# Packing causal attention blocks: nine full steps a unit in place of twelve steps of mixed width

## The diff under test

The 12 blocks of a unit go into nine steps (`BLOCKS` is now a list of lists): the blocks of 384 and 128 columns of the same queries share a bank, and the two blocks of 256 columns (one of each half of the queries) share another (`MIXED` is the number of that step). Every step is then 512 columns wide, with one exponential of 512 columns for each head. The values of the second block of the mixed step are added one step later (`value_blocks`), at the start of the second half of the queries. The maxima get 18 items of a full bank in place of 20 items of several widths (kinds A, B, E and F); where a bank holds two different tiles of queries, VectorE takes its maximum in two instructions. Steps with two diagonal blocks get two GpSimd selects. `LEAD` goes from 16 to 12, and the task tables of the body and of the last batch are made anew for 36 slots in place of 48. The loads of one group of stacks are issued at slot 2 in place of slot 3.

```diff
 GROUPS, GH = 4, 4
-STEPS = 12
+STEPS = 9
+MIXED = 2
 CH = 512
 PARTS = 3
 MROW = PARTS * D
 SIDE = 64
-LEAD = 16
+LEAD = 12
 NST, NRING, NSET = 3, 4, 3
 STACK_LOADS = 12
...
 NEG = -3.0e38
 
 
-BLOCKS = [(0, 0), (0, 2), (0, 3), (0, 1), (1, 0), (1, 1), (1, 6), (1, 2), (1, 4), (1, 7), (1, 5), (1, 3)]
-DIAG_ORDER = (2, 3, 9, 11, 4, 1, 8, 6, 7, 10, 5, 0)
-def width(n):
-    qc, kb = BLOCKS[n]
+BLOCKS = [[(0, 0)], [(0, 1), (0, 3)], [(0, 2), (1, 6)], [(1, 4)], [(1, 5), (1, 7)], [(1, 0)], [(1, 1)], [(1, 2)], [(1, 3)]]
+ITEMS = ('BF', 'EA', 'FF', 'FF', 'AE', 'AF', 'EA', 'EF', 'BF')
+def width(qc, kb):
     return (qc + 1) * CH - max(qc * CH, kb * P)
 
 
-def is_diag(n):
-    qc, kb = BLOCKS[n]
-    return kb >= 4 * qc
-def diag_item(s):
-    s = DIAG_ORDER[s]
-    if s in (0, 1):
-        return s, 0, P * (s + 1), (0, 1)
-    if s < 6:
-        return 2 + (s - 2) // 2, 0, P * (3 + (s - 2) // 2), ((s - 2) % 2,)
-    if s in (6, 7):
-        return s - 2, CH, P * (s - 5), (0, 1)
-    return 6 + (s - 8) // 2, CH, P * (3 + (s - 8) // 2), ((s - 8) % 2,)
-FULL = (1, 2, 3, 4, 7, 8, 9, 11)
-def full_item(s):
-    k = FULL.index(s)
-    return 4 + k // 2, k % 2
+def placed(n):
+    found, at = [], 0
+    for qc, kb in BLOCKS[n]:
+        found.append((qc, kb, at))
+        at += width(qc, kb)
+    assert at == CH
+    return found
+def diagonals(n):
+    return [at for qc, kb, at in placed(n) if kb >= 4 * qc]
+def value_blocks(n):
+    return [(n, k) for k in range(len(BLOCKS[n])) if (n, k) != (MIXED, 1)] + [(MIXED, 1)] * (n == MIXED + 1)
+def item_segments():
+    rest = {k: [(c, p) for c in range(2) for p in range(2)] for k in "AE"}
+    rest["B"] = [(c, None) for c in range(2)]
+    rest["F"] = [(t, p) for t in range(4, TT) for p in range(2)]
+    found = {}
+    for n, kinds in enumerate(ITEMS):
+        for half, kind in enumerate(kinds):
+            c, p = rest[kind].pop(0)
+            found[n, half] = {"A": [(4 * c + 2, c * CH, 3 * P, p), (4 * c, c * CH, P, p)],
+                              "B": [(4 * c + 1, c * CH, 2 * P, k) for k in range(2)],
+                              "E": [(4 * c + 3, c * CH, 4 * P, p)],
+                              "F": [(c, 0, CH, p)]}[kind]
+    assert not any(rest.values())
+    return found
+SEGMENTS = item_segments()
 
...
 TASKS = {
-    0: [("DN", 1, 2)],
-    1: [("DN", 1, 3), ("FT", 1)],
-    2: [("UPG", 0, 0), ("UPG", 0, 1), ("FT", 0)],
-    4: [("LNS", 0), ("UPU", 0, 0), ("FP", 0)],
-    5: [("UPU", 0, 1), ("V", 0, 1), ("XC", 0), ("LNS", 1), ("LNS", 2)],
...
+    1: [("UPG", 0, 1), ("XC", 0)],
+    2: [("V", 0, 1), ("YT", 3, 1), ("FT", 1)],
+    3: [("DN", 1, 3), ("XC", 1)],
+    4: [("UPU", 0, 0), ("LNS", 0), ("LNS", 1)],
+    5: [("UPU", 0, 1), ("V", 1, 1), ("LNS", 2), ("LNS", 3)],
+    6: [("V", 1, 0), ("FP", 0), ("LNR",)],
...
+    34: [("QK", 1, 0, 1), ("MT", 0), ("YT", 3, 0), ("YT", 2, 1)],
+    35: [("V", 0, 0), ("DN", 1, 1)],
 }
 SLOTS = GROUPS * STEPS
...
@@ -140,27 +147,28 @@
 
 
 def maxima_at(kind, slot, half):
-    return [("MX", slot, half)] if has_max(kind, slot) and names_of(kind, ("MX", slot, half)) else []
+    return [("MX", slot, half)] if has_max(kind, slot) else []
 
...
@@ -225,8 +233,7 @@
 def names_of(kind, t):
 
     if t[0] == "MX":
-        s = max_of(kind, 0, t[1])[2]
-        return (0, 1) if t[2] == 0 or s in FULL else ()
+        return (0, 1)
     return () if t[0] in ("LNS", "LNR", "LNA", "XC") else ("",)
 
...
-def diag_count(N_unit, n):
-    return 2 * GH * N_unit + sum(is_diag(m) for m in range(n + 1))
+def diag_count(unit, n):
+    each = [len(diagonals(m)) for m in range(STEPS)]
+    return unit * sum(each) + sum(each[:n + 1])
 
...
@@ -742,36 +750,38 @@
 
             def scores(i, g, n, p):
 
-                qc, kb = BLOCKS[n]
-                w = width(n)
                 if n == 0 and p == 0:
 
                     pe.wait_ge(mrow_in[g], 16 * GH * (i + 1))
                     if (g, i) == (0, 0):
                         pe.wait_ge(kc_in, 32)
-                q0 = (qc + 1) * CH - w
-                for a in range(2):
-                    index = GH * (STEPS * (4 * i + g) + n) + 2 * p + a
-                    wait(pe, exp_done, index - NST + 1)
-                    rows = slice(SIDE * a, SIDE * a + MROW + 2)
-                    nc.tensor.matmul(st[:, (GH * n + 2 * p + a) % NST, 0:w], k_st[rows, g, p, kb * P:(kb + 1) * P],
-                                     q_st[rows, g, p, q0:q0 + w], start=True, stop=True).then_inc(st_ready, 1)
+                for qc, kb, at in placed(n):
+                    w = width(qc, kb)
+                    q0 = (qc + 1) * CH - w
+                    for a in range(2):
+                        index = GH * (STEPS * (4 * i + g) + n) + 2 * p + a
+                        if at == 0:
+                            wait(pe, exp_done, index - NST + 1)
+                        rows = slice(SIDE * a, SIDE * a + MROW + 2)
+                        mm = nc.tensor.matmul(st[:, (GH * n + 2 * p + a) % NST, at:at + w],
+                                              k_st[rows, g, p, kb * P:(kb + 1) * P],
+                                              q_st[rows, g, p, q0:q0 + w], start=True, stop=True)
+                        if at + w == CH:
+                            mm.then_inc(st_ready, 1)
 
             def maxima(kind, i, slot, half):
 
                 _, g, s = max_of(kind, i, slot)
                 t_ring = ("MX", slot, half)
-                if half == 0:
-                    t, k0, w, heads = diag_item(s)
-                    if s == 0 and (kind, g) != ("pro", 0):
-                        batch_of = 0 if kind == "pro" else i + (slot + LEAD) // SLOTS
-                        pe.wait_ge(stack_in[g], 16 * STACK_LOADS * (batch_of + (g > 0)))
-                else:
-                    t, p = full_item(s)
-                    k0, w, heads = 0, CH, (p,)
-                for k, p in enumerate(heads):
+                found = SEGMENTS[s, half]
+                diag = [k0 + w == (t + 1) * P for t, k0, w, _ in found]
+                if (s, half) == (0, 0) and (kind, g) != ("pro", 0):
+                    batch_of = 0 if kind == "pro" else i + (slot + LEAD) // SLOTS
+                    pe.wait_ge(stack_in[g], 16 * STACK_LOADS * (batch_of + (g > 0)))
+                at = 0
+                for k, (t, k0, w, p) in enumerate(found):
                     for a in range(2):
                         if k == 0:
                             dst, ready = take(kind, i, t_ring, a)
@@ -779,39 +789,45 @@
                             b = bank(kind, t_ring, a)
                             dst, ready = ring[:, b, :], ring_ready[b]
                         rows = slice(SIDE * a, SIDE * a + MROW)
-                        mm = nc.tensor.matmul(dst[:, k * w:(k + 1) * w], q_st[rows, g, p, t * P:(t + 1) * P],
-                                              k_st[rows, g, p, k0:k0 + w], start=k == 0, stop=half == 1)
-                        if half == 1:
+                        mm = nc.tensor.matmul(dst[:, at:at + w], q_st[rows, g, p, t * P:(t + 1) * P],
+                                              k_st[rows, g, p, k0:k0 + w], start=k == 0, stop=not diag[0])
+                        if not diag[0]:
                             mm.then_inc(ready, 1)
-                if half == 0:
-                    n = len(heads)
+                    at += w
+                if diag[0]:
+                    n = len(found)
+                    pitch = found[-1][2]
                     for h in range(2):
                         keys = P - 64 * h
                         for a in range(2):
                             b = bank(kind, t_ring, a)
                             rows = slice(SIDE * a, SIDE * a + 64)
-                            mm = nc.tensor.matmul(ring[:, b, 0:n * w].rearrange("p (s w) -> p s w", s=n)[:, :, w - keys:w],
-                                                  ident64[rows, h, :], tri[rows, 0:n, 0:keys], start=False, stop=h == 1)
+                            tail = ring[:, b, CH - n * pitch:CH].rearrange("p (s w) -> p s w", s=n)[:, :, pitch - keys:pitch]
+                            mm = nc.tensor.matmul(tail, ident64[rows, h, :], tri[rows, 0:n, 0:keys], start=False, stop=h == 1)
                             if h == 1:
                                 mm.then_inc(ring_ready[b], 1)
 
...
 
-                qc, kb = BLOCKS[n]
-                w = width(n)
-                if is_diag(n):
-                    pe.wait_ge(tri_done, diag_count(4 * i + g, n))
+                unit = 4 * i + g
+                if diagonals(n):
+                    pe.wait_ge(tri_done, diag_count(unit, n))
                 else:
 
-                    pe.wait_ge(exp_done, GH * (STEPS * (4 * i + g) + n + 1))
-                if n in (0, 4):
-                    wait(pe, acc_out, 2 * (4 * i + g) + qc)
-                for j in range(GH):
-                    mm = nc.tensor.matmul(acc[32 * j:32 * j + D + 1, CH - w:CH], v_pad[:, kb, GH * g + j, :],
```

(128 more changed lines are left out.)

## The computation

```python
x = L0_attn_x                      # (8, 1024, 256)
xn = _layernorm(x)
# s = attention
qkv = xn @ W_attn + b_attn         # 16 heads of 16, q and k get the rotary turn
att = softmax(where(causal, q @ k.T / sqrt(16), -inf))
s = (att @ v) @ W_proj + b_proj
# feed-forward, int weights / 127, hidden size 768
h = silu(xn @ wg.T) * (xn @ wu.T)
g = silu(h @ wd.T)
return x + s * g
```

## Where the time went without the edit

| what | before |
|---|---|
| time, median of 3 runs | 1310.66 us (1308.68 to 1311.75) |
| profiled execution: time, span | 1310.76 us, 1309.0 us |
| TensorE busy | 1253.6 us, 96% |
| VectorE busy | 1007.0 us, 77% |
| ScalarE busy | 973.5 us, 74% |
| GpSimd busy | 697.3 us, 53% |
| chain that ended last | TensorE 90%, ScalarE 5%, VectorE 3% |
| exponential of 512 / 384 / 256 / 128 columns | 597 / 491 / 385 / 271 ns |
| maximum over 512 / 384 columns | 682 / 549 ns |
| start of one 512-column matmul to the next of its group | 0.21 to 0.22 us |
| start of a pair of 512-column maxima matmuls to the start of the values behind it (507.33 to 507.64) | 0.31 us |
| one mask of GpSimd over four heads | 0.64 us |
| two 512-column score matmuls (one on each half of the rows) to the next work | 0.23 us |

### Profiler output for the unedited kernel

One profiled execution on the slowest core, in us unless ns is written; L12 is line 12 of the kernel. 1 busy time (PEld: TensorE's weight loads), 2 busy tenths in 40 slices (PEclk: granted clock), 3 DMA queues, 4 the chain that ended last, 5 costly groups with the idle time before them and its releaser, 6 DMA issues.

```text
span 1309.0 us, 30884 instructions
## 1 busy us (share of the span) xinstructions
PE 1253.6 (96%) x11580; PEld 565.5 (43%) x11580; DVE 1007.0 (77%) x1970; ACT 973.5 (74%) x2120; POOL 697.3 (53%) x859
## 2 busy tenths in 40 slices
PE   3789999999999999999999999999999999999986
PEld 2334444444344443544444443444435444444433
DVE  6678788887888878887888878888788878878712
ACT  4458777787878878787877878788787878778763
POOL 4437343674528735485436745287354854364552
PEclk9989999999999999999999999999999999999989
DMA  4130012302041030301223020410303012220101
GB/s 150 58 114 3 34 51 65 99 1 77 24 130 35 2 99 28 112 26 43 58 69 96 2 84 16 131 34 3 98 32 108 25 43 58 73 60 2 34 1 49
DMA packets 55657, 72.71 MB, mean 56 GB/s; under 512 B 8330, under 2 KB 34384, under 8 KB 55508
## 3 DMA queue, kind: packets, MB, share of 16 engines
q1 hardware_dynamic: 55496, 70.73, 17.5%
q10 hardware_dynamic: 12, 0.01, 0.0%
HBM read 44.96 MB, written 25.17 MB: 54 GB/s over the span
## 4 chain that ended last, share of the span: by engine, by line
PE 90%; ACT 5%; DVE 3%; issue 1%; POOL 1%; POOLq 0%; DVEq 0%; ACTq 0%
PE ring L820 35%; PE acc L812 21%; PE st L758 15%; PE ring L782 9%; PE ring L793 3%; PE ring L893 3%; ACT pexp L1022 2%; PE ring L929 1%; PE ring L830 1%; PE ring L908 1%; DVE mx_a L1181 1%; ACT parts L1061 1%; ACT th L1076 0%; ACT ynT L1087 0%; DVE ln L1211 0%
## 5 line engine op out<-in xcount | busy, mean ns | idle before, releaser
L1022 ACT ACTIVATE pexp<-st 128x512 f32<-128x512 f32 (+3 forms) x1536 | 662.9, 490 | 93.7 <-PE st L758 80.3
L1181 DVE TENSOR_REDUCE mx_a<-ring 128x1 f32<-128x512 f32 (+3 forms) x896 | 533.0, 644 | 84.3 <-PE ring L793 50.0
L1473 POOL TENSOR_SCALAR_AFFINE_SELECT pexp<-pexp 128x512 f32<-128x512 f32 x256 | 163.1, 637 | 451.3 <-ACT pexp L1022 444.9
L812 PE MATMUL acc<-pexp,v_pad 128*17 128x512 f32 (+3 forms) x3072 | 325.2, 496 | 4.9 <-POOL pexp L1473 4.3
L758 PE MATMUL st<-q_st,k_st 50*128 50x512 f16 (+3 forms) x1536 | 279.3, 335 | 9.8 <-ACT pexp L1022 5.7
L782 PE MATMUL ring<-k_st,q_st 48*128 48x512 f16 (+3 forms) x1536 | 250.0, 326 | 9.4 <-ACT ups L1067 3.7
L1181 DVE TENSOR_REDUCE mx_b<-ring 128x1 f32<-128x384 f32 (+3 forms) x384 | 212.2, 594 | 36.3 <-PE ring L793 33.4
L758 PEld LDWEIGHTS st<-q_st,k_st 50*128 50x128 f16 x1536 | 82.2, 93 | 361.9 <-ACT pexp L1022 253.1
L1503 POOL TENSOR_TENSOR hf<-ga,ups 128x512 f32<-128x512 f32 x96 | 122.1, 1272 | 72.3 <-issue 39.0
L793 PE MATMUL ring<-tri,ident 64*128 64x128 bf16 (+2 forms) x1536 | 114.1, 216 | 0.0
L1512 POOL TENSOR_TENSOR hT<-hf,hT 128x512 f16<-128x512 f32 x96 | 111.3, 1160 | 1.8
(11 more groups left out here) (149 smaller groups left out, 1541.2 us busy)
## 6 DMA issues: line engine op xcount, KB each, us to landing
parts_scratch<-parts SPq DMA_DIRECT2D x32, 512.0 KB, 2.8
q_st<-parts_scratch SPq DMA_DIRECT2D x186, 64.0 KB, 2.2
k_st<-parts_scratch SPq DMA_DIRECT2D x186, 64.0 KB, 2.2
xo<-in_x SPq DMA_DIRECT2D x32, 256.0 KB, 3.2
out<-xo SPq DMA_DIRECT2D x32, 256.0 KB, 2.2
xn<-in_x SPq DMA_DIRECT2D x7, 1024.0 KB, 6.0
q_st<-mT SPq DMA_DIRECT2D x126, 4.0 KB
xn<-in_x SPq DMA_DIRECT2D x2, 512.0 KB, 6.1
```

Of the source, the lines that this page charges most:

```text
L812: mm = nc.tensor.matmul(acc[32 * j:32 * j + D + 1, CH - w:CH], v_pad[:, kb, GH * g + j, :], pexp[:, GH * (n % NSET) + j, 0:w], start=n in ...
L1022: nc.scalar.activation(pexp[:, GH * (n % NSET) + j, 0:w], st[:, (GH * n + j) % NST, 0:w], ACT.Exp, scale=1.0 / (QK_SCALE * np.sqrt(D))).th ...
L1181: nc.vector.reduce_max(dst, ring[:, b, 0:len(heads) * w].rearrange("p (s w) -> p s w", w=w), AX.X)\
L1473: nc.gpsimd.affine_select(out=t, in_=t, compare_op=ALU.is_ge, fill=0.0, base=0, pattern=[[0, GH], [1, P]], channel_multiplier=-1).then_inc ...
```

## On the chip

Run time went down by 3.6%.

The changed kernel takes 1264.07 us (median of 4 runs, 1260.37 to 1266.82) against 1310.65 us. The ratio is 0.9642, with a 95% interval from 0.9613 to 0.9671: 46.6 us less. The four runs fall into two pairs: 1260.4 and 1261.5 us at a mean granted clock of TensorE of 0.996, and 1266.7 and 1266.8 us at 0.989 to 0.991; the kernel before had 0.989 to 0.991 in all fourteen runs of it made beside the experiments, so at like clock the gain is nearer 44 us. The profiled execution of the changed kernel has a span of 1258.6 us; it is the fastest of the four.

A forecast was written before the change was run, and what follows sets the result against it. The prediction took TensorE as the bound, busy 149.41 of 150 us. Savings of 12, 9, 21 and about 5 us make 47; less 11 given back leaves 36, so 1274 us, range 1252 to 1298.

The forecast's parts named there:

- TensorE as the bound, columns unchanged: Steady batches: TensorE is busy 149.41 of 150 us; streamed columns of scores, maxima and values stay as they are.
- Fixed cost of starting values, 12 us: Value groups: three starts fewer in each of 32 units, 0.13 us fixed each, save 12 us.
- the change ahead of them, 9 us: Change of work ahead of the values, 0.09 us each, saves 9 us more.
- Narrow steps wait for ScalarE and GpSimd, 21 us: Narrow blocks: TensorE waits about 0.65 us for exponentials and mask, counted once a unit; full banks save 21 us.
- Eight mask-adding matmuls fewer a unit and a shorter last unit, 5 us: Fewer mask-adding matmuls, and a last unit with 36 exponentials in place of 48, save about 5 us.
- 11 us given back: Costs of extra VectorE maxima, two masks in a row in three steps a unit, and step 5's exponentials awaiting step 3's values.
- The strongest way to slower, 96 late second masks of 0.6 us each: Double-mask steps: TensorE stands 0.6 us in all 96, 58 us, ending near 1322 us; slower overall had chance 0.07.
- the smaller number of exponentials: Rival for the 48-exponential run: fewer exponentials paid, so restoring them costs 15 to 45 us; no chance given.
- The tables made anew: Rival for the kernel before with new task tables: they bring most of the gain, 1265 to 1285 us; no chance given.

The follow-up runs named there:

- two regroupings: Kernel before with value groups joined into 9 a unit: 1339.6 us; changed kernel with four value groups a unit moved ahead of the second scores: 1319.2 us.

## Review

### Why the prediction was right

The time fell by 46.6 us to 1264 us; 1274 us was forecast, inside a range of 1252 to 1298, and the direction was right. The main cause: TensorE changes less often between kinds of work that divide its array differently (pairs of matmuls on the two halves of the rows, matmuls with 128 output rows, and groups with few output rows). Each change costs 0.09 to 0.10 us that the busy share doesn't show. Nine full steps a unit have 149 of them a batch in place of 186: 37 x 0.095 = 3.5 us of the 5.57 us that a batch became shorter, 28 of 44.6 us for the eight. Putting 16 such changes a batch back into the changed kernel, by tearing two value groups a unit in two, cost 9.4 us and no added wait; by that run's 0.08 us a change it would be 24 of 44.6.

- **TensorE as the bound, columns unchanged.** Right. TensorE is busy for 149.06 of 150 us in the changed kernel as well, against 149.41 before, so the gain lies wholly in what fills this time.
- **Fixed cost of starting values, 12 us, and of the change ahead of them, 9 us.** The mechanism was right and its count too small. The first size is met: TensorE's time from the starts of value groups to the next work fell by 1.52 us a batch, 12.2 us for eight. But the forecast counted two changes for each of three value groups fewer a unit, 192 in all, and none at tasks. Tasks stand in 36 slots of a batch in place of 45, each with a change on both sides, which saves 144 more; five changes a batch came back inside the tasks, where transposes of the maxima (8 output rows) now stand beside full matmuls. In all 296 changes fewer, 28 us, where the forecast had 21.
- **Narrow steps wait for ScalarE and GpSimd, 21 us.** Right for ScalarE and near in size, wrong for GpSimd. Pairs of scores or maxima of which the second member came late, and the waits among them, cost about 2.2 us a batch less, 18 us in all. The start of the values at 505.08 us, which was read as a wait for the mask, comes 0.31 us after the last maxima matmul (504.77): the columns and the change, no wait. From 245 to 1159 us of the kernel before no value group is seen to wait for a mask. That the gain depends on the packing shows in the kernel before with only the value groups joined: its changes fell from 186 to 162 a batch, and yet it took 1339.6 us, 29 us more, because the narrow scores then came without a pause and TensorE waited 29.1 us in place of 5.7 on exponentials. The 18 us are a remainder from two traces, not isolated by a run.
- **Eight mask-adding matmuls fewer a unit and a shorter last unit, 5 us.** Not shown as it was meant. The masks' columns stay the same, in fewer and wider matmuls, and no part of the gain could be put down to them. The ends of the program gave 6 us beyond the eight batches' share in the two profiled executions, but the granted clock of the last stretch was 0.89 to 0.90 before and 0.99 after. When the changed kernel ran with 0.93 there, its last batch took 135.1 us in place of 131.8, so about half of the 6 us, if not more, is the clock.
- **11 us given back, for VectorE's extra maxima, the double masks and exponentials that wait for values of the mixed step.** Too much; with the changes that were not counted this is why the forecast lay 10 us high. VectorE got 8 us more work, not 19, was busy for 127.0 of 150 us as forecast, and cost nothing visible. The double masks made TensorE wait about once a batch for half a microsecond, and all waits at changes rose by 0.6 us a batch, 5 us. With the measured sizes the sum is 28 + 18 - 5, 4 for the rest of the value starts and tasks, and 6 at the ends: 51 us, against 50.4 us between the two profiled executions. The medians lie 46.6 us apart.
- **The strongest way to slower, 96 late second masks of 0.6 us each.** It did not come: eight waits on masks in the whole run, 4.1 us in sum. In the other steps both masks were done before the turn of the values.

Of the rivals, the smaller number of exponentials holds for a small part: with 48 exponentials a unit put back, the changed kernel took 7.1 us more. The tables made anew were not shown to pay by themselves: spread over the twelve steps of the kernel before they made it 1501 us. What they contribute within nine steps stays open, except that the smaller number of slots with tasks is part of the count of changes. The shorter lead of the maxima (12 slots in place of 16) and the loads issued a slot earlier were not tried alone either.

### What to carry to other kernels

Where TensorE is at 99% busy, measure distances between starts against the columns: changes between half-row pairs, full matmuls and narrow-output groups each cost about 0.1 us here, and work of one kind placed together saves them. Count such changes per loop for a forecast, on every side, tasks included. But group only as far as the consumer keeps pace: the scores of this kernel must stand about as far apart as ScalarE needs for their exponentials, and two regroupings that saved changes and broke that spacing cost 29 and 57 us.

### What the runs showed of the hardware

- The change of kind costs the same 0.092 to 0.098 us (median) in all directions met, the one from a full-row task to values included (0.31 us where 0.21 to 0.22 is streaming), though both use all 128 rows. Inside the tasks a switch from 128 to 8 output rows costs it too (0.31 us), and a switch from 16-bit to 32-bit operands of one shape costs nothing (0.21 us).
- A pair of matmuls on the two halves of the rows streams in the time of one (0.22 to 0.23 us for two of 512 columns). If the second member waits for a bank, the first does not wait for it: in one pair of 384 columns the second started 0.39 us after the first.
- 384 exponentials more, from splitting the shared banks, raised ScalarE's busy time from 935.5 to 959.3 us, 62 ns each on average; the means of single instructions (311 ns for 128 columns, 517 for 384, against 598 for 512) would have made it more. In the Trainium skill, ScalarE: Activation LUTs, What ACT_TABLE_LOAD costs, it is said that activations back to back overlap by about 93 ns; the trace agrees that they overlap.
